# NF4 weights decoded from pair middles, a sign and a folded half gap in place of fifteen ramps

**Trace summary.** The page is one execution under the profiler, slowest core; times in us unless marked ns, Lnnn a source line. Parts: engine busy times, 40 slices in busy tenths (PEclk is TensorE's granted clock), DMA queues, the critical chain, the costliest instruction groups (busy, mean ns, idle before and its releaser), DMA issues.

```text
span 3423.5 us, 41157 instructions
## 1 busy us (share of the span) xinstructions
PE 3037.4 (89%) x14326; PEld 2465.3 (72%) x14336; DVE 2700.3 (79%) x3463; ACT 2296.4 (67%) x3083; POOL 1559.7 (46%) x904
## 2 busy tenths in 40 slices
PE   7999999989999999999966677789987877777799
PEld 6888788878888888888754555568775665566577
DVE  5899999878888888888779999984547678888842
ACT  5876777658888888888656665555446666666631
POOL 5635278872333233323266654554435443343431
PEclk9999999999999999999988898899998888899899
DMA  5454344432222222222175543342222221211111
GB/s 180 145 172 138 116 136 136 148 131 100 81 78 76 92 81 84 74 84 81 56 265 190 197 142 105 128 168 79 63 79 74 74 68 62 68 62 62 62 44 53
DMA packets 231118, 362.26 MB, mean 106 GB/s; under 512 B 19456, under 2 KB 114688, under 8 KB 230912
## 3 DMA queue, kind: packets, MB, share of 16 engines
q1 hardware_dynamic: 230912, 359.63, 31.7%
HBM read 266.90 MB, written 92.67 MB: 105 GB/s over the span
## 4 chain that ended last, share of the span: by engine, by line
DVE 20%; PE 16%; issue 7%; ACT 5%; POOL 2%; DMA 1%; DVEq 0%; SPq 0%; ACTq 0%
DVE tl_nf L231 7%; DVE tl_two L231 7%; PE tl_pa L118 4%; PE tl_pa L119 3%; PE tl_pa L120 3%; ACT tl_two L216 2%; PE tl_pt L1978 1%; DVE tl_am L196 1%; PE tl_pc L118 1%; PE tl_pc L119 1%; PE tl_pc L120 1%; ACT tl_whole L1613 1%; POOL tl_gu L1866 1%; ACT tl_nf L216 1%; DMA tl_ring<-in_L_xattn_wo 1%
## 5 line engine op out<-in xcount | busy, mean ns | idle before, releaser
L231 DVE SCALAR_TENSOR_TENSOR tl_two<-tl_two 128x1024 f32<-128x1024 f32 x294 | 450.6, 1533 | 124.5 <-ACT tl_two L216 106.5
L216 ACT ACTIVATE fr_nf_above<-fr_nf_raw,sharp 128x1024 f32<-128x1024 f32 (+1 forms) x360 | 389.5, 1098 | 117.6 <-DVE fr_nf_val L231 105.9
L216 ACT ACTIVATE tl_two<-tl_two,sharp 128x1024 f32<-128x1024 f32 x315 | 354.4, 1148 | 128.7 <-DVE tl_two L231 109.0
L231 DVE SCALAR_TENSOR_TENSOR fr_nf_val<-fr_nf_above,fr_nf_val 128x1024 f32<-128x1024 f32 (+1 forms) x336 | 402.8, 1199 | 34.8 <-ACT fr_nf_above L216 9.8
L1063 DVE CUSTOM_DVE_ANT_0 at_sc<-at_s,at_mk 128x1024 f32<-128x1024 f32 x256 | 312.3, 1220 | 116.1 <-issue 113.6
L1857 POOL TENSOR_TENSOR tl_ring_l<-tl_ring,tl_ring_h 128x1024 fp32r<-128x1024 f32 x96 | 265.3, 2769 | 199.9 <-ACT tl_ring_h L1592 199.8
L1025 ACT ACTIVATE at_pth<-at_t 128x512 fp32r<-128x512 f32 x512 | 277.3, 594 | 117.6 <-PE at_t L1125 117.2
L1078 DVE TENSOR_TENSOR at_ptl<-at_t,at_pth 128x512 fp32r<-128x512 f32 x512 | 327.3, 681 | 19.6 <-ACT at_pth L1025 19.1
L231 DVE SCALAR_TENSOR_TENSOR tl_nf<-tl_nf 128x1024 f32<-128x1024 f32 x168 | 316.3, 1883 | 22.1 <-ACT tl_nf L216 12.6
L118 PE MATMUL tl_pa<-tl_ring_h 128*128 128x512 f32 x512 | 228.1, 446 | 115.1 <-POOL tl_ring_l L1857 59.1
L1866 POOL TENSOR_TENSOR tl_gu<-tl_whole,tl_gu 128x512 fp32r<-128x512 f32 x120 | 184.4, 1536 | 295.5 <-ACT tl_whole L1613 295.5
(11 more groups left out here) (198 smaller groups left out, 8295.1 us busy)
## 6 DMA issues: line engine op xcount, KB each, us to landing
tl_raw<-dq SPq DMA_DIRECT2D x87, 512.0 KB, 3.6
tl_ring<-o_d SPq DMA_DIRECT2D x128, 256.0 KB, 3.1
tl_ring<-in_L_xattn_wo SPq DMA_DIRECT2D x128, 256.0 KB, 3.9
fr_raw<-in_L_xattn_wq SPq DMA_DIRECT2D x32, 512.0 KB, 4.5
q_d<-fr_res SPq DMA_DIRECT2D x64, 256.0 KB, 2.4
rows<-q_d SPq DMA_DIRECT2D x64, 256.0 KB, 2.6
at_inv_row<-r_d SPq DMA_DIRECT2D x64, 256.0 KB, 3.6
o_d<-at_ot SPq DMA_DIRECT2D x64, 256.0 KB, 2.0
```

The source lines that it names most:

```text
L216: act.activation(self.above[:, (s + j) % 2, 0:width], self.raw[:, s, 0:width], ACT.Relu, bias=self.sharp[:, j:j + 1], scale=SHARP).then_in ...
L231: dve.scalar_tensor_tensor(v, above, STEPS[j], v, ALU.min, ALU.add).then_inc(self.stepped.sem, 1)
```

**Timings so far.**

| what | value |
|---|---|
| time, median of 3 runs | 3427.9 us (3423.48 to 3428.45) |
| profiled execution: its own time, its span | 3425.37 us, 3423.5 us |
| TensorE matmul busy | 3037.4 us (89%) |
| VectorE busy | 2700.3 us (79%) |
| ScalarE busy | 2296.4 us (67%) |
| GpSimd busy | 1559.7 us (46%) |
| mean granted TensorE clock | 0.946 of full |
| quantiser step on VectorE, mean of one: `tl_nf`, `tl_two`, `fr_nf_val` | 1883, 1533, 1199 ns |
| table load of ScalarE, as seen ahead of Silu, 7 times | 1283 ns each |

**Task.**

```python
# shapes: x (2, 512, 1024); w1, w2 (2752, 1024); w3 (1024, 2752), all float32
# attention, router and int8 layers come first; then:
def nf4_quant_dequant(w):                      # BLOCKSIZE = 64, NF4_CODE: 16 values from -1 to 1
    shape = w.shape
    flat = w.reshape(-1, BLOCKSIZE)
    absmax = jnp.max(jnp.abs(flat), axis=1, keepdims=True)
    normalized = flat / jnp.where(absmax == 0, 1.0, absmax)
    bounds = (NF4_CODE[:-1] + NF4_CODE[1:]) * 0.5
    idx = jnp.searchsorted(bounds, normalized)
    return (NF4_CODE[idx] * absmax).reshape(shape)
...
x = x + xattn(_layernorm(x), ctx, wq, wk, wv, wo)          # 32 query heads, 8 key heads, rotary
x = x + router_mix(_layernorm(x))                          # softmax over 64, top 8, bias mix
x = x + fake_quant(_layernorm(x)) @ fake_quant(ctx)
dq1, dq2, dq3 = map(nf4_quant_dequant, (w1, w2, w3))
h = jax.nn.silu(einsum('bsd,hd->bsh', xn, dq1)) * einsum('bsd,hd->bsh', xn, dq2)
x = x + einsum('bsh,dh->bsd', h, dq3)                      # xn = _layernorm(x)
```

**Modification.** Neighbouring codes are taken in pairs. Seven ramps on the boundaries between pairs sum up to the middle of the pair in `val`, made by the same two instructions as before. VectorE then subtracts it from the input, ScalarE takes the sign of the difference in place, and three leaky ramps (Prelu) on ScalarE turn the middle in `val` into half the gap of the pair, less a constant. VectorE adds the constant and multiplies by the sign, and adds the middle. A unit has 11 passes on ScalarE (15 before) and 10 on VectorE (15 before), laid on 12 steps (15 before), the last of which has two VectorE passes; step 8 has none, and step 9 has two ScalarE passes.

```diff
--- before.py
+++ after.py
@@ -51,19 +51,33 @@
 BOUNDS = (CODE[:-1] + CODE[1:]) * np.float32(0.5)
 
 
-def exact_step(a, b):
-
-    d = np.float32(b - a)
-    for c in (d, np.nextafter(d, np.float32(9)), np.nextafter(d, np.float32(-9))):
-        if np.float32(a + c) == b:
-            return float(c)
-    raise AssertionError
-
-
-
-STEPS = [exact_step(a, b) for a, b in zip(CODE[:-1], CODE[1:])]
-NS4 = len(STEPS)
+def steps_between(values):
+
+    at, steps = np.float32(values[0]), []
+    for goal in values[1:]:
+        d = np.float32(goal - at)
+        near = (d, np.nextafter(d, np.float32(9)), np.nextafter(d, np.float32(-9)))
+        best = min(near, key=lambda c: abs(float(np.float32(at + c)) - float(goal)))
+        steps.append(float(best))
+        at = np.float32(at + best)
+    return steps
+
+
+
+
+
+
+MIDS, CUTS = BOUNDS[0::2], BOUNDS[1::2]
+STEPS = steps_between(MIDS)
+NP4 = len(STEPS)
+FOLDS = [(1.0, -0.021310321986675262, -1.037769079208374), (1.0, -0.1317858248949051, -4.437220573425293),
+         (0.21557743847370148, -0.1695622205734253 * 0.21557743847370148, -3.5628702640533447)]
+HALF = 0.02236413210630417
 SHARP = 2.0 ** 40
+TINY = 1e-30
+SIGNS = NP4 + len(FOLDS)
+NS4 = NP4 + len(FOLDS) + 2
+NA4, ND4 = NP4 + len(FOLDS) + 1, NP4 + 3
 
 
 
@@ -146,7 +160,7 @@
         self.maxed = event("nf_maxed")
         self.normed = event("nf_normed")
         self.above_done = event("nf_above_done")
-        self.stepped = event("nf_stepped", 2 * NS4)
+        self.stepped = event("nf_stepped", 2 * ND4)
         self.finished = event("nf_finished", 2)
 
     def blocks(self, ap, width):
@@ -171,7 +185,7 @@
 
     def load_early_sync(self, sp, n, s, parts, width=D):
         if n >= 2:
-            sp.wait_ge(self.stepped.sem, (n + 1) * NS4)
+            sp.wait_ge(self.stepped.sem, (n + 1) * ND4)
         w = width // len(parts)
         for k, part in enumerate(parts):
             sp.dma_start(self.raw[:, s, k * w:(k + 1) * w], part).then_inc(self.loaded[s], 16)
@@ -209,29 +223,55 @@
                            ALU.mult).then_inc(self.normed.sem, 1)
 
     def above_scalar(self, act, n, s, steps, width=D):
+
+        w = slice(0, width)
+        x, fold = self.raw[:, s, w], self.above[:, 1, w]
         for j in steps:
-            if j == 0:
-                act.wait_ge(self.normed.sem, self.normed.done(n))
-            act.wait_ge(self.stepped.sem, n * NS4 + (j - 1 + 2 * NS4))
-            act.activation(self.above[:, (s + j) % 2, 0:width], self.raw[:, s, 0:width], ACT.Relu,
-                           bias=self.sharp[:, j:j + 1], scale=SHARP).then_inc(self.above_done.sem, 1)
+            f = j - NP4 - 2
+            if j < NP4:
+                if j == 0:
+                    act.wait_ge(self.normed.sem, self.normed.done(n))
+                    act.wait_ge(self.stepped.sem, n * ND4 + ND4 + NP4)
+                elif j == 1:
+                    act.wait_ge(self.stepped.sem, n * ND4 + 2 * ND4)
+                else:
+                    act.wait_ge(self.stepped.sem, n * ND4 + 2 * ND4 + j - 1)
+                act.activation(self.above[:, j % 2, w], x, ACT.Relu,
+                               bias=self.sharp[:, j:j + 1], scale=SHARP).then_inc(self.above_done.sem, 1)
+            if f == 0:
+                act.wait_ge(self.stepped.sem, n * ND4 + 2 * ND4 + NP4 + 1)
+                act.activation(x, x, ACT.Sign, bias=self.sharp[:, SIGNS:SIGNS + 1]).then_inc(self.above_done.sem, 1)
+            if f >= 0:
+                scale, _, slope = FOLDS[f]
+                if f:
+                    act.wait_ge(self.above_done.sem, n * NA4 + NP4 + 1 + f)
+                act.activation(fold, fold if f else self.val[:, s, w], ACT.Prelu, bias=self.sharp[:, NP4 + f:NP4 + f + 1],
+                               scale=scale, alpha=slope).then_inc(self.above_done.sem, 1)
 
     def step_vector(self, dve, n, s, steps, before, width=D):
-
+        w = slice(0, width)
+        x, v, fold = self.raw[:, s, w], self.val[:, s, w], self.above[:, 1, w]
         for j in steps:
-            v = self.val[:, s, 0:width]
-            above = self.above[:, (s + j) % 2, 0:width]
-            dve.wait_ge(self.above_done.sem, n * NS4 + (j + 1))
-            if j == 0:
-                dve.wait_ge(self.stored[s], before * 16 + 16)
-                dve.tensor_scalar(v, above, STEPS[0], float(CODE[0]), ALU.min, ALU.add).then_inc(self.stepped.sem, 1)
-            else:
-
-                dve.wait_ge(self.stepped.sem, n * NS4 + (j + 2 * NS4))
-                dve.scalar_tensor_tensor(v, above, STEPS[j], v, ALU.min, ALU.add).then_inc(self.stepped.sem, 1)
+            if j < NP4:
+                above = self.above[:, j % 2, w]
+                dve.wait_ge(self.above_done.sem, n * NA4 + (j + 1))
+                if j == 0:
+                    dve.wait_ge(self.stored[s], before * 16 + 16)
+                    dve.tensor_scalar(v, above, STEPS[0], float(MIDS[0]), ALU.min, ALU.add).then_inc(self.stepped.sem, 1)
+                else:
+                    dve.wait_ge(self.stepped.sem, n * ND4 + (j + 2 * ND4))
+                    dve.scalar_tensor_tensor(v, above, STEPS[j], v, ALU.min, ALU.add).then_inc(self.stepped.sem, 1)
+            elif j == NP4:
+                dve.wait_ge(self.stepped.sem, n * ND4 + 2 * ND4 + NP4)
+                dve.tensor_tensor(x, x, v, ALU.subtract).then_inc(self.stepped.sem, 1)
+            elif j == NS4 - 1:
+                dve.wait_ge(self.above_done.sem, n * NA4 + NA4)
+                dve.scalar_tensor_tensor(fold, fold, HALF, x, ALU.add, ALU.mult).then_inc(self.stepped.sem, 1)
+                dve.wait_ge(self.stepped.sem, n * ND4 + 2 * ND4 + NP4 + 2)
+                dve.tensor_tensor(v, fold, v, ALU.add).then_inc(self.stepped.sem, 1)
 
     def finish_gpsimd(self, pool, n, s, width=D):
-        pool.wait_ge(self.stepped.sem, n * NS4 + 3 * NS4)
+        pool.wait_ge(self.stepped.sem, n * ND4 + 3 * ND4)
         v = self.blocks(self.val[:, s], width)
         pool.tensor_tensor(v, v, self.am[:, s, 0, 0:width // BLK].unsqueeze(2).broadcast_to((P, width // BLK, BLK)),
                            ALU.mult).then_inc(self.finished.sem, 1)
@@ -292,8 +332,11 @@
 
         @block.gpsimd
         def _(pool):
-            for j in range(NS4):
-                pool.memset(sharp[:, j:j + 1], -SHARP * float(BOUNDS[j]))
+            for j in range(NP4):
+                pool.memset(sharp[:, j:j + 1], -SHARP * float(CUTS[j]))
+            for f in range(len(FOLDS)):
+                pool.memset(sharp[:, NP4 + f:NP4 + f + 1], FOLDS[f][1])
+            pool.memset(sharp[:, SIGNS:SIGNS + 1], -TINY)
             pool.memset(ident[:], 0.0).then_inc(zeroed, 1)
             pool.wait_ge(zeroed, 1)
             pool.affine_select(out=ident[:], in_=ident[:], compare_op=ALU.not_equal, fill=1.0,
```

**After the run.** Faster: a run takes 5.6% less time than it did.

The changed kernel takes 3236.44 us (median of 4 runs, 3235.21 to 3236.89) against 3427.3 us before: a ratio of 0.9444, 95% interval [0.9428, 0.9461], or 191 us less. The forecast was 3223 us within 3165 to 3295.

The account below looks back on a forecast made before the run. TensorE was taken to bound front and attention, VectorE's queue the tail, nearly full in its first stretch and delaying TensorE in the second. The gains 6 + 74 + 125 = 205 us gave 3223 us, range 3165 to 3295 us.

Parts of the forecast that it names:

- 6 us to front and attention: Front and attention: TensorE busy 250.0 and 249.6 of 250 us, so only about 6 us, from the front's start.
- ScalarE has four passes fewer a unit and isn't the limit: Tail units: ScalarE's four removed passes got no time of their own, as ScalarE was not taken to set the pace.
- 125 us from VectorE's passes alone: Second tail stretch, 21 units: five VectorE passes fewer a unit, 6.1 us each, 129 us, counted as 125 us.
- the gain can't exceed TensorE's idle time of about 160 us: Second tail stretch: an upper limit on the gain, set by TensorE's idle time of about 160 us.
- 74 us for the first tail stretch: First tail stretch, 12 units: VectorE nearly full, so its five removed passes, 6.1 us a unit, count in full.
- The other thing the forecast took at nothing: Quantiser passes on VectorE: some took longer than the median before; nothing was counted for these.
- The waits at the end of a unit: Second tail stretch: subtract, sign, three dependent folds and two last passes bring new waits, lowering 129 to 125 us.
- The other side: Attention and tail: Prelu or Sign need table loads, up to six a unit; about 3460 us; no separate chance given.

**Why the prediction was right, and where its steps missed.**

**The main cause.** The kernel is 191 us faster mainly because VectorE does five of fifteen quantiser passes less in each of 33 tail units, where TensorE waited for results that stood behind them in VectorE's queue. With those passes alone left out of the kernel before, it took 3267.97 us against 3424.64 us, 156.7 us less, and the trace has 145.0 us of it in the tail. ScalarE's four passes alone left out gave 16.8 us. Leaving out both gave 203.7 us, so some 30 us needed both. The first tail stretch below runs from the block maximum of the first of 12 units to that of the first of the other 21 (803.6 us before), the second from there to the end (888.8 us before). In the first, TensorE's waits that end with VectorE fell from 102.8 to 74.0 us, and its largest single one, for GpSimd's low halves, from 46.8 to 33.9 us.

**Right: where the time is.** The forecast gave 6 us to front and attention, since TensorE was busy 250 of 250 us there, and 199 us to the tail. By the two traces they gave 4.5 us and 184 us. TensorE's wait for the add into X behind the quantiser in the second tail stretch fell from 130.5 to 62.2 us. The place inside the front was missed: the forecast put its 6 us at the start, where the pipeline fills, but TensorE is busy 44.54 us of the first 62.5 us in both traces. What went is a single wait of 5.7 us for VectorE's `rows`, between 250 and 375 us.

**Wrong step: "ScalarE has four passes fewer a unit and isn't the limit".** The second stretch was forecast at 125 us from VectorE's passes alone and gave 123.5 us, but not for that reason. With VectorE's passes alone gone it shortened by 82.7 us, VectorE's wait for ScalarE's ramps grew from 106.5 to 175.4 us, and leaving out ScalarE's four passes too took off another 35.0 us. Written twice in the changed kernel, four ramps a unit cost 52 us. ScalarE was busy 58% of that stretch (513 of 889 us), and yet VectorE waited for it: the two engines hand two buffers to and fro, so a pass of either can stand in the other's way. That the term came out is luck: VectorE's passes alone were sized too high and ScalarE's were left out.

**Wrong step: "the gain can't exceed TensorE's idle time of about 160 us".** TensorE idled 176 us in the second stretch before, and its idle time fell by 94.6 us. The other 28.9 us of the 123.5 us came out of its busy time, as the granted clock rose from 0.89 to 0.96. The forecast had no term for the clock, which came with 44.7 us in the whole tail.

**Mis-sized term: 74 us for the first tail stretch, which gave 60.5 us.** The forecast counted VectorE's passes in full, since VectorE was nearly full. Evenly spread and without the new end of a unit, VectorE's passes alone gave 62.3 us in this stretch, and with ScalarE's 71.6 us; so the term was too high for VectorE alone. In the changed kernel VectorE's busy time there fell by 80.3 us (641.2 to 560.9), more than forecast, but its idle time rose by 19.8 us, and the difference is the 60.5 us. A new wait of the unit's last step for the last of three folds, 22.0 us in that stretch, is as large as that rise. With the folds a step earlier and the sign last, the wait was 2.2 us, but the stretch only 7.3 us shorter, as VectorE's busy time rose by 16.9 us for the same instructions.

The other thing the forecast took at nothing was that passes are longer than 1.23 us beside GpSimd. In this stretch a quantiser pass on VectorE took 1.84 us in the mean before and 2.04 us after, and 77 of 180 took over 1.4 us before, 62 of 120 after. Every one of them overlapped a GpSimd instruction, and 73 and 54 of them ended 0.9 to 1.3 us after it. One in the timeline of the changed kernel took 3.27 us, began inside one of GpSimd and ended 1.09 us behind it (columns: start us, length us, engine, line and operation):

```profile
1771.57 3.15 POOL L1900 TENSOR_TENSOR tl_ring_l<-tl_ring,tl_ring_h 128x1024 fp32r<-128x1024 f32 x1 [2.81 <-ACT tl_ring_h L1635]
...
1772.54 3.27 DVE L271 TENSOR_TENSOR tl_nf<-tl_nf 128x1024 f32<-128x1024 f32 x1
```

That is what a pass looks like that does nearly all its work after the other engine is done. The Trainium skill, "SBUF — State Buffer", section "SBUF: two separate sides", says that VectorE with two SBUF inputs and GpSimd take one port pair in turn and that the loser is blocked for the whole instruction; these two rows agree. How the 13.5 us that this term fell short divide between the wait and the longer passes is open.

**The waits at the end of a unit.** The forecast took 4 us off the second stretch for them (129 to 125 us) without a row behind it. Putting the folds first made the kernel 34.5 us faster (3201.94 us), and the second stretch 24.8 us shorter by the traces: that is what the order of ScalarE's last passes cost. This kernel is also 19 us faster than the one that only leaves passes out on fifteen even steps (3220.95 us). By the traces the second stretch has this difference, 740.5 against 771.1 us. In the latter VectorE still waits there 61 us for bare semaphore instructions, which stand in the place of the passes; whether they are the cause was not tested.

**The other side did not come.** The forecast's strongest rival was that Prelu or Sign share no table with Silu, Exp and Copy, so that the folds bring table loads of 1.283 us each and the kernel takes about 3460 us. The trace has 19 loads, as before, and none at a fold or sign, so both functions are served by the tables already in use. The Trainium skill, "ScalarE: Activation LUTs", section "Table sets: the hidden batching unit", says that cheap functions, of which it names relu, copy, identity and abs, stand in every set; by the 19 loads Prelu and Sign behave the same way here.

**What to carry to other kernels.**

Price a removed pass by the stage in which it lies: of 402 us less busy time on VectorE, the 169 us in front and attention came with 4.5 us less time, and the 233 us in the tail, where the matmul engine waited behind it, with 184 us. When two engines hand buffers to each other, neither is free of cost at 58% busy; work out what the second one allows once the first is relieved. Compare layouts with care: the same five passes were worth 157 us spread evenly beside fifteen ramps, 187 us spread evenly beside eleven, and 279 us put two by two into the changed kernel, where the pairs and the chain at the end of a unit are not told apart. Let the passes that need the least input come first: a mere reordering at the end of each unit gave 34.5 us.

**What was not expected of the hardware.**

Part of the gain came through TensorE's clock: in the second tail stretch its granted clock rose from 0.89 to 0.96, and the same matmuls took 28.9 us less busy time; in the first, 0.92 to 0.94 and 15.8 us. Matmuls of 128x512 in the timeline last 0.63 us in a stretch that follows a wait of 3.7 us, at a granted clock of 0.51, and 0.40 us from 1774.8 us on, after work without a pause, at 0.98; the mean granted clock of a stretch mixes these two levels, 1.2 and 2.4 GHz:

```profile
1771.10:1774.50 3.40, 3.40 (x9) 2.67 (x9) 3.37 (x3) 1.43 (x2) 2.93 (x1) 0.51 0.68 214
1774.50:1777.00 2.50, 2.50 (x12) 2.00 (x11) 1.91 (x2) 1.16 (x2) 1.34 (x2) 0.98 0.15 44
...
1773.70 0.63 PE L133 MATMUL tl_pa<-tl_ring_l,tl_ring_h 128*128 128x512 f32 x1
...
1774.80 0.40 PE L133 MATMUL tl_pa<-tl_ring_l,tl_ring_h 128*128 128x512 f32 x1
```

The front's passes on VectorE, whose input `above` lies in PSUM, were never lengthened beside GpSimd in the kernel before, at most 1.228 us a pass though 255 of 336 of them overlapped a GpSimd instruction, where the tail's, with both inputs in SBUF, took up to 3.446 us. The subtraction that the change brings has both inputs in SBUF, and in the front it took up to 3.433 us (first the passes of before, then the subtraction):

```profile
L231 DVE SCALAR_TENSOR_TENSOR fr_nf_val<-fr_nf_above,fr_nf_val x336: 626/1225/1228, 50.4 to 742.7; 128x1024 f32<-128x1024 f32 x161, 128x512 f32<-128x512 f32 x7
...
L266 DVE TENSOR_TENSOR fr_nf_raw<-fr_nf_raw,fr_nf_val x24: 1215/1226/3433, 68.3 to 725.1; 128x1024 f32<-128x1024 f32 x23, 128x512 f32<-128x512 f32 x1
```
